# A feed-forward output computed as three float32r products, channels on the partitions, between the products that feed it

**Profile.** One profiled execution on the slowest core, in us unless ns is written; L12 is line 12 of the kernel. 1 busy time (PEld: TensorE's weight loads), 2 busy tenths in 40 slices (PEclk: granted clock), 3 DMA queues, 4 the chain that ended last, 5 costly groups with the idle time before them and its releaser, 6 DMA issues.

```text
span 2146.8 us, 79979 instructions
## 1 busy us (share of the span) xinstructions
PE 2085.0 (97%) x35069; PEld 1462.3 (68%) x35069; DVE 1618.2 (75%) x3245; ACT 1532.8 (71%) x3125; POOL 506.0 (24%) x1141
## 2 busy tenths in 40 slices
PE   6999999999888999999999999999999999999997
PEld 4888888888555466767666676766766666676753
DVE  6335244443576999989999998999999899998950
ACT  4444444443136688888888888888888888888897
POOL 2101010101011122221322313132231313223253
PEclk9999999999998999999999999999999999999998
DMA  6444474423134121112222212222221222221011
GB/s 206 132 145 133 134 153 153 136 82 100 40 59 77 34 44 45 43 44 44 64 57 52 64 38 69 47 60 59 48 68 39 64 59 51 55 47 49 4 63 41
DMA packets 99986, 155.77 MB, mean 73 GB/s; under 512 B 13176, under 2 KB 79990, under 8 KB 99638
## 3 DMA queue, kind: packets, MB, share of 16 engines
q1 hardware_dynamic: 98822, 149.88, 26.7%
q10 hardware_dynamic: 816, 0.79, 0.1%
HBM read 98.72 MB, written 51.71 MB: 70 GB/s over the span
## 4 chain that ended last, share of the span: by engine, by line
PE 64%; ACT 3%; DVE 2%; issue 1%; POOL 0%; POOLq 0%; ACTq 0%
PE ring L327 21%; PE sc L1287 21%; PE pv L1317 20%; ACT pr L1226 3%; PE sc L1336 1%; DVE ring L340 1%; PE sc L1326 0%; DVE mx L338 0%; PE sc L1358 0%; PE sc L1348 0%; DVE mx L340 0%; ACT fs L1259 0%; ACT zt L1233 0%; POOL yo L1195 0%; POOLq L1041 0%
## 5 line engine op out<-in xcount | busy, mean ns | idle before, releaser
L1226 ACT ACTIVATE pr<-sc 128x512 f32<-128x512 f32 (+3 forms) x2560 | 1213.5, 538 | 226.4 <-PE sc L1287 203.4
L1287 PE MATMUL sc<-qs,ks 99*32 99x512 bf16 (+3 forms) x10240 | 829.0, 349 | 8.8 <-issue 6.3
L340 DVE CUSTOM_DVE_ANT_0 ring<-ring,mask 128x1024 f32<-128x1024 f32 (+2 forms) x976 | 713.1, 790 | 18.7 <-PE ring L327 15.0
L1317 PE MATMUL pv<-pr,vq 128*17 128x256 f32 (+1 forms) x9216 | 697.1, 368 | 1.1 <-POOL pr L1128 0.4
L327 PE MATMUL ring<-ks,qs 96*32 96x512 bf16 (+3 forms) x9976 | 692.0, 347 | 4.8 <-DVE mx L338 2.6
L338 DVE TENSOR_REDUCE mx<-ring 128x1 f32<-128x1024 f32 x496 | 596.0, 1222 | 96.7 <-PE ring L327 74.4
L1287 PEld LDWEIGHTS sc<-qs,ks 99*32 99x32 bf16 x10240 | 337.7, 95 | 225.0 <-ACT pr L1226 66.0
L327 PEld LDWEIGHTS ring<-ks,qs 96*32 96x32 bf16 x9976 | 323.0, 96 | 158.9 <-DVE mx L340 15.5
L1128 POOL TENSOR_SCALAR_AFFINE_SELECT pr<-pr 128x256 f32<-128x256 f32 x512 | 208.1, 408 | 932.4 <-ACT pr L1226 925.9
L1317 PEld LDWEIGHTS pv<-pr,vq 128*17 128x17 f32 x9216 | 306.9, 97 | 117.0 <-issue 9.5
L695 ACT ACTIVATE g<-psH,b1c 128x512 f32<-128x512 f32 x128 | 88.1, 689 | 239.0 <-PE psH L738 239.0
(11 more groups left out here) (103 smaller groups left out, 1370.9 us busy)
## 6 DMA issues: line engine op xcount, KB each, us to landing
qk_scr<-parts SPq DMA_DIRECT2D x64, 384.0 KB, 3.2
qs<-qk_scr SPq DMA_DIRECT2D x96, 256.0 KB, 4.1
ks<-qk_scr SPq DMA_DIRECT2D x96, 256.0 KB, 4.0
v_scr<-vp SPq DMA_DIRECT2D x64, 136.0 KB, 2.8
vq<-v_scr SPq DMA_DIRECT2D x16, 544.0 KB, 3.7
x_in<-in_x SPq DMA_DIRECT2D x16, 512.0 KB, 4.2
y<-in_x SPq DMA_DIRECT2D x16, 512.0 KB, 4.3
y_scr<-y SPq DMA_DIRECT2D x16, 512.0 KB, 2.9
```

Of the source, the lines that this page charges most:

```text
L340: ins = nc.vector.tensor_tensor_reduce(out=piece, in0=piece, in1=mask[:, MW - keys:MW], scale=1.0, scalar=NEG, op0=ALU.add, op1=ALU.max, a ...
L1226: nc.scalar.activation(pr[h // 2][probs(n, s)][:, h % 2, q0:], sc[i % 3][:, q0:], ACT.Exp).then_inc(sc_done, 1)
L1287: ins = pe.matmul(to[r:r + COLS, q0:], k[:, h, j * P + r:j * P + r + COLS], q[:, h, c * CH + q0:(c + 1) * CH], start=True, stop=True)
L1317: ins = pe.matmul(pv[VROWS * h:VROWS * h + VW, q0:q1], vq[n % 3][:, j, h], pr[h // 2][probs(n, s)][:, h % 2, q0:q1], start=s == FIRST[c] a ...
```

**Starting point.**

| | before |
|---|---|
| median of 3 runs | 2145.93 us (2145.07 to 2149.5) |
| profiled execution | 2148.91 us, span 2146.8 us, granted clock 0.988 |
| TensorE busy | 2085.0 us (97%) |
| VectorE / ScalarE / GpSimd busy | 1618.2 / 1532.8 / 506.0 us |
| chain that ended last | TensorE 64%, ScalarE 3%, VectorE 2% |

**Task.**

```python
x = L0_attn_x
xn = _layernorm(x, axis=-1)
lt = xn[:, 1:17]; even, odd = lt[:, ::2], lt[:, 1::2]
m1 = (even[:, :4, :, None] * odd[:, :4, None, :]).reshape(B, 1024, 256)
m2 = (even[:, 4:, :, None] * odd[:, 4:, None, :]).reshape(B, 256, 1024)
h = gelu(xn @ W1.T + scale * einsum('bsd,bhd->bsh', xn, m1) + b1)
ffn = h @ W2.T + scale * einsum('bsh,boh->bso', h, m2) + b2
out = x + causal_attention(xn, 16 heads of 16, WQ, WK, WV, WO) + ffn
```

**Patch.** The output's weights and the gelu's result are split into float32r high and low halves. TensorE makes the output transposed, 128 output channels on the partitions and 512 tokens as columns, three products for each of 8 blocks of hidden channels and each half of the channels, laid two blocks behind the hidden products. After that ScalarE copies the sum into SBUF, and at the end of the slot, behind the projections and the turn, TensorE transposes it back into `psVY`, from where VectorE adds x. GpSimd makes the high half of the gelu's result, VectorE the low one. The weights' own addend is made by GpSimd for the first batch and by VectorE, a block at a time, for the others. The work of slot 2 comes in another order, and buffers are single where they were double. The maxima units of slots 16 and 17 lie behind the hidden products alone.

```diff
-UNITS_IN = [[1] * HT + [4] * TT, [2, 1] * (HT // 2) + [NA - 36, 0, 0, 0]]
+OUT_LAG = 2
+GB = 3
+
+UNITS_IN = [[2, 3] * (HT // 2), [2, 3] * (HT // 2 - 1) + [2, NA - 37]]
...
-        xn = sb("xn", [P, TT, D])
+        xn = shared["mask"][:].rearrange("p (t d) -> p t d", d=D)
...
-        eff2 = [sb(f"eff2{v}", [P, HT, D]) for v in range(2)]
-        g = sb("g", [P, HT, CH])
-        y = [sb(f"y{u}", [P, TT, D]) for u in range(2)]
+        eff2 = sb("eff2", [P, HT, D])
+        e2h = sb("e2h", [P, HT, D], F32R)
+        e2l = sb("e2l", [P, HT, D], F32R)
+        g = sb("g", [P, 2, CH])
+        gh = sb("gh", [P, GB, CH], F32R)
+        gl = sb("gl", [P, GB, CH], F32R)
+        y = sb("y", [P, TT, D])
+
+        yT = w_sb[:, 0:2].rearrange("p w c n -> p w (c n)")
...
+                def high_hidden(m):
+                    for k in range(HT):
+                        j = HT * m + k
+                        pool.wait_ge(g_ready, j + 1)
+                        if j >= GB:
+                            pool.wait_ge(g_used, j - GB + 1)
+                        nc.gpsimd.tensor_scalar(gh[:, j % GB], g[:, k % 2], 1.0, 0.0, ALU.mult, ALU.add).then_inc(gh_ready, 1)
+
+                def first_own_output():
+
+                    pool.wait_ge(own2_loaded, 16)
+                    pool.wait_ge(even_loaded, 16)
+                    pool.wait_ge(odd_ready, 1)
+                    outer = g[:, 0].rearrange("p (c i w) -> p c i w", c=KD, i=RANKS)
+                    for r in range(HT // KD):
+                        if r >= 1:
+                            pool.wait_ge(own_step, 2 * r)
+                        nc.gpsimd.tensor_tensor(outer, even[:, RANKS:2 * RANKS, r::RANKS].unsqueeze(1).broadcast_to([P, KD, RANKS, D // RANKS]),
+                                                odd[:, :, RANKS:2 * RANKS].unsqueeze(3).broadcast_to([P, KD, RANKS, D // RANKS]), ALU.mult).then_inc(own_step, 1)
+                        pool.wait_ge(own_step, 2 * r + 1)
+                        rows = eff2[:, KD * r:KD * (r + 1)].rearrange("p c (i w) -> p c i w", i=RANKS)
+                        nc.gpsimd.tensor_tensor(rows, outer, rows, ALU.add).then_inc(rows2_ready if r == HT // KD - 1 else own_step, 1)
...
+                def high_output(b):
+                    act.wait_ge(rows2_ready, b + 1)
+                    if b >= 1:
+                        act.wait_ge(g_used, HT * CB * b)
+                    nc.scalar.activation(e2h[:], eff2[:], ACT.Identity).then_inc(e2h_ready, 1)
+
+                def turned_output(m):
+                    act.wait_ge(g_used, HT * (m + 1))
+                    if m == 0:
+                        act.wait_ge(wl_ready, 1)
+                    else:
+                        act.wait_ge(y_made, 2 * m)
+                    for half in range(2):
+                        nc.scalar.activation(yT[:, half], psVY[half][:].rearrange("p t d -> p (t d)"), ACT.Identity).then_inc(yT_out, 1)
+
                 def gelu(m):
-                    if m >= 1:
-                        act.wait_ge(y_made, 2 * m)
                     for k in range(HT):
-                        act.wait_ge(h_ready, HT * m + k + 1)
-                        nc.scalar.activation(g[:, k], psH[k % 2][:], ACT.Gelu, bias=b1c[:, k:k + 1]).then_inc(g_ready, 1)
-                        if k == 1 and m + LAG < NCH:
+                        j = HT * m + k
+                        act.wait_ge(h_ready, j + 1)
+                        if j >= 2:
+                            act.wait_ge(gl_ready, j - 1)
+                        nc.scalar.activation(g[:, k % 2], psH[k % 2][:], ACT.Gelu, bias=b1c[:, k:k + 1]).then_inc(g_ready, 1)
...
-                                pe.wait_ge(y_ready, 2 * (m - 1 - LAG) + half + 1)
+                                pe.wait_ge(yT_out, 2 * (m - LAG) + half + 1)
...
-                def hidden(m):
-                    b, u = m // CB, m % XT
-                    for k in range(HT):
-                        if HT * m + k >= 2:
-                            pe.wait_ge(g_ready, HT * m + k - 1)
-                        if m % CB == 0:
-                            pe.wait_ge(eff1_ready, b + 1)
-                        at = slice(k * P, (k + 1) * P)
-                        in_parts(psH[k % 2][:], eh[:, :, at], el[:, :, at], u).then_inc(h_ready, 1)
-                        first_maxima(m + LAG, k)
-
-                def outputs(m):
-                    b = m // CB
-                    pe.wait_ge(g_ready, HT * (m + 1))
-                    if m % CB == 0:
+                def hidden(m, k):
+                    b, u, j = m // CB, m % XT, HT * m + k
+                    if j >= 2:
+                        pe.wait_ge(g_ready, j - 1)
+                    if m % CB == 0 and k == 0:
+                        pe.wait_ge(eff1_ready, b + 1)
+                    at = slice(k * P, (k + 1) * P)
+                    in_parts(psH[k % 2][:], eh[:, :, at], el[:, :, at], u).then_inc(h_ready, 1)
+
+                def outputs(m, k):
+
+                    b, j = m // CB, HT * m + k
+                    if k == 0 and m % CB == 0:
                         pe.wait_ge(eff2_ready, b + 1)
                     for half in range(2):
+                        if k == 0 and m >= 1:
+                            pe.wait_ge(y_ready, 2 * (m - 1) + half + 1)
+                        elif k == 0:
+                            pe.wait_ge(v_out, 2 * LAG + half + 1)
+                        to, at = psVY[half][:].rearrange("p t d -> p (t d)"), slice(half * P, (half + 1) * P)
+                        terms = [(e2h, gh), (e2l, gh), (e2h, gl)]
+                        for i, (w, part) in enumerate(terms):
+                            if i == 0 and half == 0:
+                                pe.wait_ge(gh_ready, j + 1)
+                            if i == 2 and half == 0:
+                                pe.wait_ge(gl_ready, j + 1)
+                            ins = pe.matmul(to, w[:, k, at], part[:, j % GB], start=k == 0 and i == 0, stop=k == HT - 1 and i == len(terms) - 1)
+                    ins.then_inc(g_used, 1)
+
+                def feed(m):
+                    for k in range(HT + OUT_LAG):
+                        if k < HT:
+                            hidden(m, k)
+                            first_maxima(m + LAG, k)
+                        if k >= OUT_LAG:
+                            outputs(m, k - OUT_LAG)
+
+                def turn_back(m):
+                    for half in range(2):
+                        pe.wait_ge(yT_out, 2 * m + 2)
                         if m + LAG < NCH:
                             pe.wait_ge(v_out, 2 * (m + LAG) + half + 1)
-                        else:
-                            pe.wait_ge(y_ready, 2 * (m - 1) + half + 1)
                         for t in range(2 * half, 2 * half + 2):
-                            for k in range(HT):
-                                ins = pe.matmul(psVY[half][:, t % 2], g[:, k, t * P:(t + 1) * P], eff2[b % 2][:, k], start=k == 0, stop=k == HT - 1)
-                            if t % 2 == 1:
-                                ins.then_inc(y_made, 1)
-                            first_maxima(m + LAG, HT + t)
-                            if m == NCH - 1 and t == TT - 2:
-                                turn_maxima()
+                            for o in range(2):
+                                ins = pe.transpose(psVY[half][:, t % 2, o * P:(o + 1) * P], yT[:, o, t * P:(t + 1) * P], ident[:])
+                        ins.then_inc(y_made, 1)
+                        if m == NCH - 1 and half == 0:
+                            turn_maxima()
 
                 turn(0)
                 for i in SLOTS_ALL:
-                    if 0 <= i - LAG:
-                        hidden(i - LAG)
+                    if 0 < i - LAG:
+                        feed(i - LAG)
                     if i < NCH:
                         projections(i)
+                    if i == LAG:
+                        feed(0)
                     if 0 <= i - LAG:
-                        outputs(i - LAG)
+                        turn_back(i - LAG)
...
+                def low_hidden(m):
+                    b = (m + LAG) // CB
+                    own = m + LAG < NCH and (m + LAG) % CB == 1
+                    for k in range(HT):
+                        j = HT * m + k
+                        first_maxima(m + LAG, k)
+                        dve.wait_ge(gh_ready, j + 1)
+                        if j >= GB:
+                            dve.wait_ge(g_used, j - GB + 1)
+                        nc.vector.tensor_tensor(gl[:, j % GB], g[:, k % 2], gh[:, j % GB], ALU.subtract).then_inc(gl_ready, 1)
+                        if own:
+                            own_output(b, k)
...
                 def finish(m):
-                    u = m % 2
-                    for k in range(HT):
-                        first_maxima(m + LAG, k)
-                    dve.wait_ge(y_loaded[u], 16 * (m // 2 + 1))
+                    dve.wait_ge(y_loaded, 16 * (m + 1))
```

(119 more changed lines are left out.)

18 lines of the change are left out of this document (8 added, 10 removed).

**Estimate beforehand.** TensorE was taken to set the time in the projection slots. Stands 46 + 4, late adds 9 and clock 4, less products 24, end 8 and start 5, made 26 us slower: 2172 us, range 2148 to 2192.

**Outcome.** The kernel now needs 3.4% more time.

The changed kernel takes 2220.39 us, median of 4 runs (2216.81 to 2222.33), beside 2145.65 us for the kernel before, also of 4 runs: 1.0344 times as long (95% interval 1.0329 to 1.036), 74.7 us more. The profiled execution took 2216.81 us, with a span of 2214.8 us and a mean granted clock of 0.971; before, it took 2148.91 us, with a span of 2146.8 us and a clock of 0.988.

A forecast was written before the change was run, and what follows sets the result against it.

The forecast's parts named there:

- The side: Whole kernel: slower than before, chance 0.72; faster 0.2, within 0.2% 0.08.
- the low clock: Slots with stands of TensorE: gaps go with a lower granted clock, estimated to cost 4 us.
- The start: Start of the kernel: first own weights off VectorE and hidden products later may give back 5 us.
- the stands: End of slots 3 to 15: TensorE waits for VectorE's copy of V, 46 us plus 4 us in slots 14 and 15.
- Cheaper products: Output products with transposes, up to slot 15: 1.7 us per slot cheaper, 24 us over 14 slots.
- The output waiting for VectorE's add of x: Six slots where a batch's weights are made: late add holds the next output 1.5 us each, 9 us in all.
- The end 8 us shorter: Slots 16 and 17: maxima units spread by two and three behind the hidden products give back about 8 us.

**Why the prediction was wrong.**

The side was right and the size was not: 26 us slower was forecast, the kernel is 74.7 us slower, and 2220 us lies above the range of 2148 to 2192. The step that failed most is the price of the low clock behind each stand, put at 4 us and measured at 25 us. The start was off by 16 us, and the stands themselves by 9 us.

The main cause of the measured outcome is the place of the output products. Before, they stood behind the projections as 14 us of TensorE work that needed nothing new from the other engines. In that time the helpers (ScalarE, VectorE and GpSimd) finished the slot: the parts of Q and K, the statistics, the copy of V (5.8 us after the turn began), the float32r copy of the turned chunk, and the load of the gelu's table (7.6 us after). The change laid the output between the hidden products, ahead of the projections, and TensorE then stood for 57.4 us in slots 3 to 14, each time for the copy of V that the transposes back need. When the old kernel, with its old products, had its output, and with it VectorE's add of x, moved ahead of the projections and nothing else, it took 2236.22 us instead of 2144.73: 61.2 us of stand and 26.0 us of slowed products in the same slots.

Step by step:

- Cheaper products, 1.7 us a slot: right. Undisturbed, hidden and output products take 22.3 us and the transposes 0.8 us, instead of 25.0 us, which is 1.9 us less. (The forecast subtracted lengths of records, 13.98 and 1.04 us; from start to start these are 13.6 and 0.8 to 0.9 us.)
- TensorE stands about 4.2 us a slot for the copy of V, 2 us in slots 14 and 15, 50 us together: the mechanism was right, and the size nearly. The stands were 4.4 to 4.7 us in plain slots, and 6.4 us in slots 5, 9 and 13, where VectorE also makes the low half of the hidden weights ahead of V. Slot 14 had 2.4 us and slot 15 had 1.8 us. They sum to 59.2 us.
- The low clock, estimated at 4 us for all slots: this term failed most. I took it from windows with a clock of 0.91, where gaps were few, and did not reckon it per slot. Behind each stand in slots 3 to 14 the clock was at 1.2 GHz; TensorE worked for 50.4 us at that level there, so its products lasted about 25 us longer in sum. With the stand filled with unread products, which kept the clock at 2.4 GHz, the kernel took 2209.11 us and those slots 11.0 us less. Waits of 8.2 us that the slowed products had covered came up there, and 6 us stay unaccounted for.
- The output waiting for VectorE's add of x, 9 us: it did not happen. No such wait is in the trace in these slots: with the clock low and the stand before it, the add was in time. With the stand filled and the clock whole the wait was there, 4.1 us in three slots.
- The start 5 us shorter: wrong in sign. It is 10.7 us longer. With the hidden products of chunk 0 moved behind the projections of chunk 2, TensorE stood for 12.3 us for the turned chunk. That this order is the cause is read from the traces and was not tested alone. Giving the first addend of the output weights back to VectorE left the time at 2216.4 us, so that addend isn't it.
- The end 8 us shorter, because row maxima units of the attention, spread out, would make TensorE wait less: right in sign, 3.6 us measured, but not by that. TensorE waited 7.4 us for these maxima before and 7.5 us after. The gain that the traces show is the cheaper products and a whole clock (1.00 instead of 0.97); new waits took a part of it back, 1.8 us for V and 2.4 us for ScalarE's copy of the output.

For the twelve slots the sum is 57.4 + 25 - 23 = 59 us, with the start's 10.7 us more and the end's 3.6 us less together 66.1 us of the span's 68.0; the rest lies in the attention.

The Trainium skill, in TensorE: Matmul & The Clock Gate, section "HAM oscillation — how this bites in real kernels", describes a kernel that falls back to the low clock at every wait of its loop and takes the loss as the throttled time times one half. The pattern is this kernel's. The rule's figure here, from the mean clock of 0.93 over 478.15 us, is an estimate of 33 us. The slowed products measured about 25 us, as TensorE itself stood idle for 17 of the 67 us at the low level, and filling the stands gave back 11.0 us; here the rule's figure is too high.

My reading also stopped one link too early. I named the copy of V as what TensorE waits for. But when the transposes back were laid 2.8 us later, behind two hidden blocks, the wait for V fell to 18.4 us and the time stayed at 2219.68 us: the third hidden block then waited for the first gelu. Of these edits only making the chain shorter helped: with VectorE's statistics behind the copy of V the kernel took 2199.33 us. Both edits together took 2199.7 us. The chance of 0.72 for slower rested on a sound ground, the cover that was lost, and the range on a wait taken as single and a clock taken as nearly free.

**What to carry to other kernels.**

When the bounding engine has no gap in a stretch, ask of its longest block not only what it costs but what finishes behind it. A block that waits for nothing and stands behind the last thing handed to the helpers is their slack, and moving it makes their whole chain visible, link by link. Reckon that chain to its last link (here 7.6 us to the first gelu, not 5.8 us to the copy of V), and price each stand with the slowed products that follow it.

**What the runs showed of the hardware.**

Each of the twelve stands in slots 3 to 14 of the changed kernel (eight of 4.4 to 4.7 us, three of 6.4 us and one of 2.4 us) had a stretch at the lower clock behind it, and the stand of 1.8 us in slot 15 had none. In slot 7, behind 4.54 us, the first hidden block had its products at 0.42 us from start to start instead of 0.23. With the transposes laid later, two stands of 1.65 and 1.68 us, with 0.63 us of transposes between them, were followed by it too: the matmuls after the second lasted 0.63 us instead of 0.39.

VectorE's subtractions of one tensor from another last longer while GpSimd multiplies or adds float32 tensors. In slot 1 of the changed kernel, beside GpSimd's addend, and in the same place without it (the first addend on VectorE):

```profile
43.99 1.59 POOL L649 TENSOR_TENSOR eff<-g,eff 128x512 f32<-128x512 f32 x1
44.38 1.75 DVE L968 TENSOR_TENSOR parts<-qk,parts 128x512 bf16<-128x512 f32 x1
```

```profile
44.71 0.68 DVE L966 TENSOR_TENSOR parts<-qk,parts 128x512 bf16<-128x512 f32 x1
```

The same subtraction took 1.75 us instead of 0.68. It ended 0.55 us after GpSimd's operation had ended (46.13 and 45.58 us), as if it had waited for it, and two more such pairs in this slot ended 0.54 and 0.55 us apart. Not every operation of VectorE is slowed: its statistics, started at 46.05 us beside GpSimd's next operation, took 1.39 us as they do elsewhere. The runs do not show what the two engines share.
